# Edge sums of a two-layer graph network in 27 sets, with the node product inside the edge stage

### What does this kernel compute?

```python
xn = _layernorm(x)                       # first layer's mixture adds two experts' answers per node
hid = relu((xn[src] + edge_attr) @ W1 + b1)          # 40000 x 256
msg = hid @ W2 + b2
x = x + xn + segment_sum(msg, dst, 2500) + attention(xn)   # then layernorm and one expert per node
```

### Which lines change?

Sets have 12 blocks, so there are 27, and a lane has three blocks. Each tile sums a fixed run of two or three sets (59 in all), which is known when the kernel is built, and a check on the edges sends other inputs to `general_messages`. The tile sum is formed features by nodes: the partial rows are the stationary side and the tile's 0/1 matrix of 125 columns moves, once for each half of the features. It therefore needs no turning, and `node_messages` is gone: ScalarE copies the sum, TensorE multiplies it by `W2` a set later, and VectorE adds the message to `x`, before or after the attention's result joins it, and measures the tile. In the mixture, the answers' gathers have 128 rows, the last three of them row 0.

```diff
-BLOCKS, SET_BLOCKS, LANE_BLOCKS = -(-EDGES // 128), 8, 2
+BLOCKS, SET_BLOCKS, LANE_BLOCKS = -(-EDGES // 128), 12, 3
-TILE_SETS, LAST_SET = 4, 3
-PART_RING = 8
+PER_TILE_SETS, MARGIN_SETS = EDGES * 256 // (TILES * 128 * SET_BLOCKS), 83
+FIRST_SET = [max(0, (PER_TILE_SETS * t - MARGIN_SETS) >> 8) for t in range(TILES)]
+LAST_SET = [min(SETS - 1, (PER_TILE_SETS * (t + 1) + MARGIN_SETS) >> 8) for t in range(TILES)]
+PART_RING = 5
...
-                            out=answer[n][:, t, :], out_offset=None, in_=answers, in_offset=bass.IndirectOffsetOnAxis(
-                                ap=way.slot[n][:, t:t + 1].bitcast(mybir.dt.uint32), axis=0)).then_inc(answered[n][t % FETCHED], 16)
+                            out=every_answer[n][:, t, :], out_offset=None, in_=answers, in_offset=bass.IndirectOffsetOnAxis(
+                                ap=way.all_slots[:, n * TILES + t:n * TILES + t + 1].bitcast(mybir.dt.uint32), axis=0)).then_inc(answered[n][t % FETCHED], 16)
...
                 def sum_tiles(s):
                     for t in tiles_after(s):
-                        first = pe.value_load(lanes.firsts[0:1, t, 2:3], min_val=0, max_val=PART_RING - 1)
                         pe.wait_ge(lane_kept, s + 1)
                         pe.wait_ge(tile_hot_ready, t + 1)
                         if t >= 1:
-                            pe.wait_ge(tile_kept, t)
-                        for k in range(TILE_SETS):
-                            last = nc.tensor.matmul(total[:, 0:DIM], tile_hot[:, t % 2, k, :],
-                                                    part[:, bass.ds(first + k, 1), :].rearrange("p a d -> p (a d)"),
-                                                    start=(k == 0), stop=(k == TILE_SETS - 1))
+                            pe.wait_ge(added, t)
+                        for f in range(KB):
+                            for m in sets_of(t):
+                                last = nc.tensor.matmul(total_T[:, f * P:(f + 1) * P], part[:, m % PART_RING, f * 128:(f + 1) * 128],
+                                                        tile_hot[:, t % 2, m - FIRST_SET[t], :], start=(m == FIRST_SET[t]), stop=(m == LAST_SET[t]))
                         last.then_inc(tile_summed, 1)
 
+                def make_messages(s):
+                    for t in tiles_after(s):
+                        pe.wait_ge(tile_kept, t + 1)
+                        for f in range(KB):
+                            last = nc.tensor.matmul(message, sum_T[:, t % 2, f * P:(f + 1) * P], attention.w.second[:, f, :],
+                                                    start=(f == 0), stop=(f == KB - 1))
+                        last.then_inc(message_ready, 1)
+
                 attention.tensor_first(pe)
...
+                for k in range(PAIRS):
+                    s = k // SET_PAIRS
+                    if k in LATER:
+                        project(k)
+                    if k == BANKS - 1:
+                        attention.tensor_keys(pe, range(3, 2 * attention.AHEAD))
+                    if at_pair(k, LANES_AT) and s >= 1:
+                        sum_lanes(s - 1)
+                    if at_pair(k, MESSAGE_AT) and s >= 3:
+                        make_messages(s - 3)
+                    if at_pair(k, TILES_AT) and s >= 2:
+                        sum_tiles(s - 2)
+                    if k % 2 == 1:
+                        attention.tensor(pe, k // 2)
                 sum_lanes(SETS - 1)
                 sum_tiles(SETS - 2)
+                make_messages(SETS - 3)
+                make_messages(SETS - 2)
                 sum_tiles(SETS - 1)
+                make_messages(SETS - 1)
...
+                def add_messages(s):
+                    for t in tiles_after(s):
+                        dve.wait_ge(message_ready, t + 1)
+                        dve.wait_ge(attention.based, TILES + t + 1)
+                        if t >= ADDED_BEFORE:
+                            dve.wait_ge(attention.joined, t + 1)
+                        nc.vector.tensor_tensor(x[:, t, :], message, x[:, t, :], ALU.add).then_inc(added, 1)
```

More of the change, by code:

```diff
@@ L27 @@
 LANES = SETS * LANES_AT_ONCE
-TILE_SETS, LAST_SET = 4, 3
-PART_RING = 8
-PART_SLACK = PART_RING - LAST_SET - 2
+PER_TILE_SETS, MARGIN_SETS = EDGES * 256 // (TILES * 128 * SET_BLOCKS), 83
+FIRST_SET = [max(0, (PER_TILE_SETS * t - MARGIN_SETS) >> 8) for t in range(TILES)]
+LAST_SET = [min(SETS - 1, (PER_TILE_SETS * (t + 1) + MARGIN_SETS) >> 8) for t in range(TILES)]
+TILE_SETS = max(last - first + 1 for first, last in zip(FIRST_SET, LAST_SET))
+PART_RING = 5
 ATTR_RING = 8
@@ L1313, in __init__ @@
         self.high_dram = nc.dram_tensor("el_high_dram", [LANES], F32).ap()
-        self.found_dram = nc.dram_tensor("el_found_dram", [TILES, 3], I32).ap()
-        self.found = p.sb("el_found", [TILES, 3], I32, outer)
-        self.most, self.excess = p.sb("el_most", [1, 1], F32, outer), p.sb("el_excess", [1, TILES], F32, outer)
+        self.found_dram = nc.dram_tensor("el_found_dram", [TILES], I32).ap()
+        self.found = p.sb("el_found", [TILES, 1], I32, outer)
+        self.most, self.excess = p.sb("el_most", [128, 1], F32, outer), p.sb("el_excess", [128, TILES], F32, outer)
+        self.outside = p.sb("el_outside", [128, 1], F32, outer)
         self.ready, self.kept, self.found_stored = (p.sem("el_" + n, False) for n in ("ready", "kept", "found_stored"))
@@ L1354, in sync_found @@
         sp.wait_ge(self.ready, 1)
[L1355 removed]
+        sp.dma_start(self.found_dram.unsqueeze(1), self.found[:]).then_inc(self.found_stored, 16)
         sp.wait_ge(self.found_stored, 16)
[L1357 removed]
+        sp.dma_start(self.firsts[:], self.found_dram.partition_broadcast(128)).then_inc(self.kept, 16)
         sp.wait_ge(self.kept, 32)
@@ L1409, in vector_steps @@
         chain.wait(dve)
-        chain.tick(nc.vector.tensor_tensor(self.first[:], self.first[:], self.limit[:], ALU.min))
+        nc.vector.tensor_tensor(self.first[:], self.limit[:, 0:1], self.first[:], ALU.subtract)
+        chain.tick(nc.vector.tensor_tensor(self.stop[:], self.stop[:], self.limit[:, 1:2], ALU.subtract))
         chain.wait(dve)
-        nc.vector.tensor_copy(self.found[:, 0:1], self.first[:])
-        nc.vector.scalar_tensor_tensor(self.end[:], self.limit[:], float(-PART_SLACK), self.first[:], ALU.add, ALU.subtract)
-        chain.tick(nc.vector.scalar_tensor_tensor(self.stop[:], self.stop[:], float(-TILE_SETS), self.first[:], ALU.add, ALU.subtract))
+        chain.tick(nc.vector.tensor_tensor(self.spread[:], self.spread[:], self.first[:], ALU.max))
         chain.wait(dve)
[L1416 to L1419, removed]
+        nc.vector.tensor_tensor(self.found[:], self.stop[:], self.spread[:], ALU.max).then_inc(self.ready, 1)
     def vector_last(self, dve):
@@ L1423, in vector_last @@
         dve.wait_ge(self.kept, 32)
-        chain.tick(nc.vector.tensor_copy(self.excess[:].unsqueeze(2), self.firsts[:, :, 1:2]))
+        chain.tick(nc.vector.tensor_copy(self.excess[:], self.firsts[:]))
         chain.wait(dve)
@@ L1427, in vector_last @@
         chain.wait(dve)
-        nc.vector.tensor_scalar(self.wide[:], self.most[:], 0.0, None, ALU.is_gt)
+        nc.vector.tensor_scalar(self.wide[:], self.most[0:1, :], 0.0, None, ALU.is_gt)
+        chain.tick(nc.vector.tensor_scalar(self.outside[:], self.most[:], 0.0, float(2 * NODES), ALU.is_gt, ALU.mult))
+        chain.wait(dve)
+        nc.vector.tensor_scalar(self.row_node[:], self.row_node[:], self.outside[:], None, ALU.add)
 class Gate:
@@ L1511, in __init__ @@
         self.slot_f = sb("slot_f", [P, TILES])
-        self.slots = sb("slots", [P, top * TILES], I32)
+        self.all_slots = sb("slots", [128, top * TILES], I32)
+        self.slots = self.all_slots[:P]
         self.slot = [self.slots[:, n * TILES:(n + 1) * TILES] for n in range(top)]
@@ L1548, in vector_steps @@
         dve.wait_ge(self.made, 2)
+        nc.vector.memset(self.all_slots[:], 0)
         nc.vector.tensor_copy(self.tile[:], self.tile_i[:])
@@ L1726, in mixture @@
         second = second_all[:P]
+        every_answer = [state[:, :, DIM:2 * DIM], second_all]
         logits_T = second[:EXPERTS].rearrange("p t d -> p (t d)")[:, 0:NODES]
@@ L2018, in _ @@
                 way.vector_steps(dve, gate)
-                origin.vector_steps(dve, way.slots[:])
+                origin.vector_steps(dve, way.slots)
                 then(nc.vector.tensor_tensor(gate.total[:], gate.best[0][:], gate.best[1][:], ALU.add))
@@ L2149, in __init__ @@
         self.measured, self.var_ready, self.std_ready, self.gained = sem("measured"), sem("var_ready"), sem("std_ready"), sem("gained")
+        self.joined = sem("joined")
         self.chain = Chain(sem("chain"))
@@ L2342, in vector @@
                     dve.wait_ge(self.based, 2 * TILES)
-                    nc.vector.scalar_tensor_tensor(x[:, t, :], xn[:, t, 0:DIM], self.std[:, t:t + 1], x[:, t, :], ALU.mult, ALU.add)
+                    if t < added_before:
```

(174 more changed lines are left out.)

22 lines of the change are left out of this document (9 added, 13 removed).

### What does the profiler show before the change?

One profiled execution on the slowest core, in us unless ns is written; L12 is line 12 of the kernel. 1 busy time (PEld: TensorE's weight loads), 2 busy tenths in 40 slices (PEclk: granted clock), 3 DMA queues, 4 the chain that ended last, 5 costly groups with the idle time before them and its releaser, 6 DMA issues. The chain is left out here.

```text
span 1258.4 us, 21021 instructions
## 1 busy us (share of the span) xinstructions
PE 1099.7 (87%) x7253; PEld 883.0 (70%) x7253; DVE 648.7 (52%) x1612; ACT 441.1 (35%) x922; POOL 492.5 (39%) x525
## 2 busy tenths in 40 slices
PE   1799998987459995599999999999997899959997
PEld 1699993556249984477788888888875645548886
DVE  7888414879445425535456565643475703153332
ACT  1477204323235533433333333343342252331110
POOL 5000002012045418657777777776673000013442
PEclk9999998998669987799999999999999899979999
DMA  6099505000826725456666666665571295265551
GB/s 134 8 162 170 91 2 130 4 1 1 258 65 187 205 80 137 119 160 182 191 198 191 205 192 200 191 194 176 173 219 54 53 348 147 66 196 195 181 172 36
DMA packets 153448, 178.62 MB, mean 142 GB/s; under 512 B 70654, under 2 KB 115542, under 8 KB 153084
## 3 DMA queue, kind: packets, MB, share of 16 engines
q1 hardware_dynamic: 124987, 103.79, 30.2%
q0 software_dynamic: 28352, 73.42, 20.6%
HBM read 137.35 MB, written 27.62 MB: 131 GB/s over the span
## 5 line engine op out<-in xcount | busy, mean ns | idle before, releaser
L2431 POOL DMA_INDIRECT em_gathered<-edge_table,el_which x313 | 301.1, 962 | 110.5 <-issue 81.5
L2108 PE MATMUL em_projected<-em_w,em_attr 128*128 128x256 f32 x1188 | 268.5, 383 | 0.0
L2108 PEld LDWEIGHTS em_projected<-em_w,em_attr 128*128 128x128 f32 x1188 | 227.5, 192 | 33.5 <-DVE em_hidden L2527 1.8
L2527 DVE TENSOR_TENSOR em_hidden<-em_projected,em_gathered 128x512 f32<-128x512 f32 x149 | 102.7, 689 | 177.2 <-PE em_projected L2108 106.4
L2555 ACT ACTIVATE em_hidden<-em_hidden 128x512 f32<-128x512 f32 (+1 forms) x157 | 98.5, 629 | 240.6 <-DVE em_hidden L2527 240.6
L2968 PE MATMUL oe_banks<-oe_wd,xn_T 128*128 x432 | 98.3, 381 | 0.0
L2882 POOL DMA_INDIRECT oe_hidden<-oe_table,oo_node x27 | 25.9, 959 | 172.1 <-DVE oo_node L1679 122.0
L2968 PEld LDWEIGHTS oe_banks<-oe_wd,xn_T 128*128 128x128 f32 x432 | 80.7, 192 | 10.0
L1811 POOL DMA_INDIRECT mx_answer<-mx_xn_rows,mo_node x47 | 44.8, 954 | 73.2 <-DVE mo_node L1677 39.9
L2911 PE MATMUL oe_banks<-xn_T,oe_w 128*128 128x500 f32 x160 | 71.2, 596 | 0.6 <-DMA oe_b<-in_ffn_b_T 0.6
L1362 POOL IOTA el_up_i<- 20x40 int32 x1 | 0.2, 161 | 144.0 <-POOLq L723 144.0
(11 more groups left out here) (527 smaller groups left out, 2242.0 us busy)
## 6 DMA issues: line engine op xcount, KB each, us to landing
em_attr<-in_edge_attr_sets SPq DMA_DIRECT2D x156, 256.0 KB, 3.6
oe_table<-state SPq DMA_DIRECT2D x20, 448.0 KB
oe_wd<-in_ffn_Wd SPq DMA_DIRECT2D x8, 1024.0 KB, 11.9
mx_answers<-em_early SPq DMA_DIRECT2D x47, 128.0 KB, 2.7
em_gathered<-edge_table,el_which POOLq DMA_INDIRECT x313, 3.6
mx_w<-in_ffn_w SPq DMA_DIRECT2D x16, 256.0 KB
state<-in_x SPq DMA_DIRECT2D x5, 448.0 KB
state<-in_x SPq DMA_DIRECT2D x1, 2240.0 KB
```

What stands on the lines that cost most here:

```text
L2108: last = nc.tensor.matmul(into[:, n * DIM:(n + 1) * DIM], attr[:, i % ATTR_RING, (n * KB + f) * 128:(n * KB + f + 1) * 128], w[:, f, :], s ...
L2431: nc.gpsimd.indirect_dma_start(out=gathered[:, n % GATHERED, :], out_offset=None, in_=edge.table, in_offset=bass.IndirectOffsetOnAxis(ap=l ...
L2527: nc.vector.tensor_tensor(pair_slots(k), ahead[:, 0:width, :], gathered[:, at:at + width, :], ALU.add).then_inc(pre_ready, 1)
```

### How long did it take before?

| what | before |
|---|---|
| median of 3 runs | 1259.61 us (1257.48 to 1261.08) |
| the profiled execution | 1260.16 us, its span 1258.4 us |
| TensorE matmul busy | 1099.7 us, 87% |
| VectorE, ScalarE, GpSimd busy | 648.7, 441.1, 492.5 us |
| edge stage | about 545 to 969 us of the span |
| 700 to 760 us | TensorE 60.00 us busy at clock 1.00, GpSimd 44.38 us in 48 gathers |
| 960 to 980 us | TensorE 13.40 of 20 us busy at clock 0.83 |

### What did the forecast say?

TensorE was taken to bound the edge stage, GpSimd close behind and setting the pace in the mixture before it. Terms -22 + 17 - 4 - 6 - 8 = -23 us gave 1236 us, range 1225 to 1248.

### What happened to the run time?

Change in run time: -2.3%.

The changed kernel takes 1231.61 us (median of 4, 1230.73 to 1234.99) against 1260.34 us before in the same comparison: ratio 0.9772, 95% interval 0.9747 to 0.9796, 28.7 us less. The profiled execution took 1231.27 us.

A forecast was written before the change was run, and what follows sets the result against it.

The forecast's parts named there:

- the edge stage +7: Edge stage, bound by TensorE: products +17 us, cheaper tile sums -4, thirteen fewer lane sums -6.
- The tail, forecast -22 us: After the last lane sum: the separate product stage goes, 35 us before, less 12.5 that remain, gives -22 us.
- The chain of the last two tiles: Behind the last lane sum: tiles 18 and 19, each a sum, copy, product and addition, about 10 us.
- One block boundary, about 2.5: After the last two tiles: one block boundary still to pay, about 2.5 us.
- The products in the edge stage, forecast +17 us: TensorE-bound edge stage: 20 node products of four passes, 0.2 us a pass, add 17 us.
- Sums and sets, forecast -10 together: Edge stage: tile sums of 12 narrower passes for 8, -3 to -4 us; thirteen fewer lane sums, about 0.5 each, -6.
- The answers, forecast -8 us: Mixture before the edge stage: forty 128-row gathers save GpSimd 10 us, 8 counted because VectorE follows close behind.
- The stall that was named as the strongest way to slower: TensorE stalls about 1.5 us per tile on the round trip, 128-row gathers no cheaper: 1275 us; slower had 0.03.

### Why was the prediction right, and where its terms were off?

**What the gain consists of.** The kernel went from 1260.34 to 1231.61 us, and the next stage began 28.45 us earlier: 10.7 us because the edge stage started sooner, 20.6 us in the tail behind the last lane sum (36.4 to 15.8 us), less 2.9 us by which the stage between grew (417.5 to 420.4 us). The main cause is work that TensorE and GpSimd no longer do on the path: shorter answer gathers, fewer groups of lane sums and cheaper tile sums, and no turns. With the node products put back into a stage of their own, but the larger sets and feature-first sums kept, the edge stage took 406.5 us, 11.0 less than before, and the tail 30.6, 5.8 less; that kernel took 1237.30 us and so kept 22 to 23 of the 28.7 us. Moving the products into the edge stage is worth the small rest: 5.7 us by the medians, 0.5 by the two traces, which stays unsettled. So the two largest terms of the forecast, -22 us for the stage that goes and +17 us for its products in the edge stage, nearly cancel: measured, 20.6 and 13.9 us leave 6.7, of which 5.8 came without moving the products, with the turns gone. The clock is no rival in the edge stage: the granted clock was 1.00, the 2.4 GHz level, from 640 to 950 us in both traces.

**The total, forecast -23 us, measured -28.7.** The three parts were each off: the tail -22 against -20.6, the edge stage +7 against +2.9, its start -8 against -10.7 us. The tail's miss is of the other sign and hides a little of the other two, so that the total is off by 5 to 6 us.

**The tail, forecast -22 us, measured -20.6.** The chain of the last two tiles was put at 10 us and took 9.2 (955.13 to 964.29). "One block boundary, about 2.5" is the step that failed: no row was given for it, and the wait behind the last statistic was 6.6 us. With the branch for unusual edges cut out of its block it was 3.0 us and the kernel took 1229.05 us, so up to 3.6 us of it went with code that never runs; in other kernels with that branch the wait was as short as 4.75 us. The kernel before paid the same kind of wait too, 5.3 us, ahead of its first turn; the boundary that went was the one that had cost 0.3 us.

**The products in the edge stage, forecast +17 us.** Twenty products of four passes at 0.2 us are 16 and not 17, and two of them stand behind the last lane sum, where the forecast counted them a second time in the chain of the last two tiles. The 18 in the stage are 15 us at 0.21 us a pass. This price was right: with all products computed twice the stage was 15.8 us longer and the kernel took 1249.18 us. Out of the stage altogether they free 13.9 us (420.4 to 406.5), so only 1 to 2 us of them had found idle time. That TensorE bounds the stage was right, and so was treating the move as a cost there.

**Sums and sets, forecast -10 together, measured -11.0.** The split was not right. A tile's 12 passes took 1.52 us of weight loads against 1.59 for 8 wider passes; that is 1.4 us for 20 tiles, and the forecast's own figures (12 at 0.126, 8 at 0.2) give under 2, not 3 to 4. The 626 instructions of the lane sums are as many as before; what is gone are the gaps in the weight loads around 13 groups of them (0.33 us before, 0.41 behind). The two gaps make 0.74 us, where the forecast took about 0.5: 13 times that is 9.6 us, an estimate, which with the 1.4 makes the 11.0. But with sets of 8 the edge stage grew by only 14.1 us beyond its waits for VectorE, and 76 more passes at 0.126 us take 9.6 of that, so a group there cost about 0.35 us; its price stays open. The Trainium skill, "TensorEngine Tiling (Array Packing)", section Tiling Modes, says under key properties that changing the tiling mode drains TensorE. The lane sums run in 32-column tiles between full-width matmuls, and the trace agrees: those gaps stand around the groups of lane sums, 25 before and 26 behind with 27 sets, 39 and 39 with 40. The rows name no cause for them.

**The answers, forecast -8 us.** VectorE was said to follow closely enough to take 2 of GpSimd's 10 us. It did not: with 125 rows put back the stretch from first answer to first edge gather was 76.9 us against 67.4, 9.5 us, and the kernel took 1244.54. Of the 10.7 us by which the edge stage started sooner, 1.0 us stands ahead of the first answer, which started at 467.3 in place of 468.3 us. The landing shortened too, from 4.3 to 3.2 us, which the sum had not counted; no run here separates what that is worth. The Trainium skill, "DMA: Bandwidth & Descriptors", section on why a DMA increments its semaphore by 16, says that a transfer runs on the largest number of engines up to 16 that divides the slowest dimension of both sides. By that, as an estimate, it would be 5 for 125 rows and 16 for 128; the same section of the Trainium skill has an exception for some direct copies issued by GpSimd. The shorter landing fits; no run here counts the engines of a gather.

**The stall that was named as the strongest way to slower.** It is real and was avoided, not absent. With the tile sum moved right behind the previous tile's product the kernel took 1246.70 us, 15.1 more, TensorE waiting for VectorE's addition; with sets of 8, where the two fall together in the order that was run, that wait was 15.1 us in 18 waits and the kernel took 1261.80 us, no gain at all. The forecast price of 1.5 us a tile was about twice the 0.8 us a wait in that trace (15.1 / 18). What the forecast did not see is that the two pairs between product and sum are what hides it: the changed kernel, which has them, waited 0.6 us once. Against sets of 8 in that order the larger set is worth 30 us, about half of it in this wait. Whether sets of 8 could keep the two apart was not tried.

### What carries over to other kernels?

Moving work from one TensorE-bound stage into another pays little; count what leaves TensorE altogether (turns, set drains, passes) and price the rest at its full duration. When a small result goes TensorE, ScalarE, TensorE, VectorE and back to the same bank, leave at least its round trip of other work between the product and the next sum (two pairs of projections here: 0.6 us of waiting in place of 12 to 15), and look for the wait on that bank when the spacing is changed. Gather full 128 rows even if some are thrown away, where GpSimd's issue sets the pace.

### What did the runs show of the hardware that was not expected?

- An indirect gather of 125 rows of 1 KB costs GpSimd 1.205 to 1.212 us, one of 128 rows 0.946 us; the larger one is cheaper and lands in 3.2 us in place of 4.2 to 4.3. The queue of GpSimd's transfers moved 28,352 packets in the kernels with 125 rows and 25,152 in those with 128, 80 more for each of the 40 gathers; that this makes the price is not shown.
- A block whose code is skipped is not free: 4.75 to 6.6 us of waiting from the last work to the next stage with the branch in the program, 3.0 us with an empty block. The wait was longer where more packets of program code were loaded during it (four at 6.6 and 6.3 us, two at 4.75, one at 3.0).
- Twelve passes with 125 moving columns and 128x128 weights (1.52 us of weight loads, 1.50 us of matmul rows) are a little cheaper than eight with 256 (1.59 and 1.99 us), so the orientation of a small sum can be chosen for what its result feeds.
